# Moving pieces of two expert routings between stages, and a bias add from GpSimd to VectorE, in a two-layer transformer kernel

**Trace summary.** The page is one execution under the profiler, slowest core; times in us unless marked ns, Lnnn a source line. Parts: engine busy times, 40 slices in busy tenths (PEclk is TensorE's granted clock), DMA queues, the critical chain, the costliest instruction groups (busy, mean ns, idle before and its releaser), DMA issues. The chain is left out here.

```text
span 1890.5 us, 27425 instructions
## 1 busy us (share of the span) xinstructions
PE 1575.3 (83%) x7934; PEld 973.4 (51%) x7935; DVE 1297.3 (69%) x2558; ACT 927.1 (49%) x1722; POOL 553.0 (29%) x589
## 2 busy tenths in 40 slices
PE   5859999999997899999976797799992799962980
PEld 3432333333333456666654454699992577751760
DVE  3748888888883158888888598466664688755332
ACT  3644777777775266666653216333330455512430
POOL 5520000000000113333222000566655777001736
PEclk9987999999998999999996798899996899975995
DMA  3532223222211000000001600355564343021685
GB/s 107 173 136 72 62 73 96 92 60 59 61 35 33 1 1 1 23 23 23 23 23 45 244 1 0 104 171 171 166 151 136 100 121 118 23 85 43 189 152 178
DMA packets 103666, 159.47 MB, mean 84 GB/s; under 512 B 17485, under 2 KB 82125, under 8 KB 102861
## 3 DMA queue, kind: packets, MB, share of 16 engines
q1 hardware_dynamic: 83214, 101.96, 15.9%
q0 software_dynamic: 19200, 52.45, 11.5%
q10 hardware_dynamic: 1152, 3.81, 0.6%
HBM read 101.15 MB, written 56.62 MB: 83 GB/s over the span
## 5 line engine op out<-in xcount | busy, mean ns | idle before, releaser
L639 DVE TENSOR_REDUCE arena<-ps 128x1 f32<-128x512 f32 x512 | 323.0, 684 | 56.3 <-PE ps L431 52.9
L589 ACT ACTIVATE arena<-ps 128x512 f32<-128x512 f32 x512 | 291.4, 599 | 95.8 <-PE ps L457 85.4
L1547 POOL DMA_INDIRECT arena<-z_dram,arena x208 | 200.4, 963 | 237.3 <-DVEq L93 136.2
L457 PE MATMUL ps<-arena 99*128 99x512 bf16 x512 | 194.8, 385 | 3.7 <-DMA arena<-arena 3.6
L431 PE MATMUL ps<-arena 96*128 96x512 bf16 x512 | 181.6, 396 | 16.6 <-DMA arena<-split_dram 16.6
L1798 PE MATMUL ps<-arena 128*128 128x128 f32 x1152 | 142.0, 276 | 0.0
L1888 POOL DMA_INDIRECT arena<-y_dram,arena x128 | 126.9, 991 | 44.1 <-issue 37.6
L467 PE MATMUL ps<-arena 128*32 128x512 f32 x1024 | 136.4, 605 | 1.0 <-ACT arena L589 0.5
L1798 PEld LDWEIGHTS ps<-arena 128*128 128x128 f32 x1152 | 136.0, 193 | 0.1
L1006 PE MATMUL ps<-arena 128*128 128x256 f32 x512 | 115.4, 383 | 13.3 <-ACT arena L1105 13.3
L993 PE MATMUL ps<-arena 128*128 128x512 f32 x256 | 117.2, 612 | 9.9 <-ACT arena L1105 6.8
(11 more groups left out here) (262 smaller groups left out, 3094.5 us busy)
## 6 DMA issues: line engine op xcount, KB each, us to landing
y_dram<-arena SPq DMA_DIRECT2D x104, 256.0 KB, 2.2
arena<-split_dram SPq DMA_DIRECT2D x384, 64.0 KB, 2.3
split_dram<-arena SPq DMA_DIRECT2D x8, 1536.0 KB, 5.4
z_dram<-arena SPq DMA_DIRECT2D x16, 512.0 KB, 3.0
zT_dram<-arena SPq DMA_DIRECT2D x8, 512.0 KB
arena<-zT_dram SPq DMA_DIRECT2D x8, 512.0 KB, 7.2
arena<-in_w_gu SPq DMA_DIRECT2D x1, 4096.0 KB, 19.6
out<-arena SPq DMA_DIRECT2D x16, 256.0 KB, 2.4
```

What stands on the lines that cost most here:

```text
L457: pe.matmul(ps[:, 3 + i % 3, :], k6[0:QROWS, r, h, kt * P:(kt + 1) * P], q6[0:QROWS, r, h, :], start=True, stop=True).then_inc(s2_done, 1)
L589: act.activation(pT[:, kt % 2, h, :], ps[:, 3 + (g * 16 + c) % 3, :], ACT.Exp).then_inc(exp_done, 1)
L639: dve.tensor_reduce(nmax[:, qt, h:h + 1], ps[:, i % 3, :], AX.X, ALU.max, negate=True).then_inc(max_done, 1)
L1547: pool.indirect_dma_start(out=self.x[:, s, n, :], out_offset=None, in_=self.source, in_offset=bass.IndirectOffsetOnAxis(ap=self.d.tokens[: ...
```

**Starting point.**

- median of 3 runs: 1894.21 us (1893.02 to 1897.15)
- the profiled execution: 1892.55 us, span 1890.5 us
- busy: PE, DVE, ACT, POOL: 1575.3, 1297.3, 927.1, 553.0 us
- embedding: GpSimd add of `b_o`, 128x1024 f32 x8: 2582 ns each
- embedding: VectorE add of positions, 128x1024 f32 x8: 1227 ns each
- embedding: VectorE subtraction into bf16 (L258), 128x512 x32: 999 ns each on average
- embedding: VectorE subtraction into f32 (L256), 128x512 x32: 690 ns each

**Task.**

```python
h = tok(x)                       # embedding + positions, 16-head softmax attention, MLP, layer norms
h = h + rwkv(norm(h))            # time-mix recurrence
h = h + moe16(norm(h))           # 16 experts
h = h + linear_attn(norm(h))     # relu linear attention
h = h + moe32(norm(h))           # 32 experts

# moe16, T = 4096 rows
scores = sigmoid(x @ router.T); sc = scores + e_bias
# 2 of 4 groups by the sum of their two best, then the 4 best experts in these
tw = scores[chosen]; tw = tw / (sum(tw) + 1e-20) * 2.5       # the experts' shares
routed = sum_k tw[:, k] * mlp(expert_k, x);  out = routed + shared_mlp(x)

# moe32
routed_idx = argmax(x @ router_w.T + router_b)               # first one of equals
out = relu(relu(x @ w1[e] + b1[e]) @ w2[e] + b2[e]),  e = routed_idx
```

**Patch.** The embedding's rows (x plus the out-projection's bias, kept for the residual) are written by VectorE instead of GpSimd. In both routings the experts' block list is computed after the one-hot rows instead of among the tables, and the counting multiplies in bf16 instead of f32 (the operands are 0 and 1). The 13 operations for the shares of the first routing move from its stage to the opening of VectorE's program in the linear attention. The argmax of the second routing, six operations over all 32 tiles, becomes five operations for each batch (and one for all), in the steps of the linear attention one batch behind.

```diff
         before = take(P)
-        ones = take(P)
+        ones = take(P, BF16)
+        beforeb = take(P, BF16)
         row_of = take(1)
         countb = take(160, BF16)
...
                         ).then_inc(gathered[s * TT + t], 16)
-                    pool.wait_ge(x_ready, pair * 2 + s + 1)
-
-                    pool.tensor_tensor(H[:, bass.ds((pair * 2 + s) * TT, TT), :], xg[:, s],
-                                       b_o.unsqueeze(1).to_broadcast((P, TT, D)), ALU.add).then_inc(x_kept, 1)
         def dve_embed(dve):
...
+            def keep_rows(b, s):
+                dve.wait_ge(x_ready, b + 1)
+                dve.tensor_tensor(H[:, bass.ds(b * TT, TT), :], xg[:, s], b_o.unsqueeze(1).to_broadcast((P, TT, D)), ALU.add).then_inc(x_kept, 1)
+
             def step(b, s, last):
                 if not last:
                     add_positions(b + 1, 1 - s)
+                keep_rows(b, s)
                 for m in range(4):
                     dve.wait_ge(part0, b * 4 + m + 1)
...
                 self.place = te()
                 self.total = take(NT * E).rearrange("p (e t) -> p e t", e=E)
                 self.run = take(NT * E).rearrange("p (e t) -> p e t", e=E)
                 self.nblk = take(E)
                 self.start = take(E)
+                self.first = take(E)
                 self.slot = take(NT * K).rearrange("p (t k) -> p t k", k=K)
                 self.sloti = take(NT * K, I32).rearrange("p (t k) -> p t k", k=K)
                 self.hi = take(NT * K).rearrange("p (t k) -> p t k", k=K)
...
                 link(dve.tensor_tensor(self.start, self.start, self.nblk, ALU.subtract))
-                wide = self.wide[:, 0:N * E].rearrange("p (n e) -> p n e", e=E)
-                link(dve.tensor_tensor(wide, self.start.unsqueeze(1).to_broadcast((P, N, E)),
-                                       count[:, 0:N].unsqueeze(2).to_broadcast((P, N, E)), ALU.is_le))
-                link(dve.tensor_reduce(self.expert, wide, AX.X, ALU.add))
-                link(dve.tensor_scalar(self.expert, self.expert, -1.0, None, ALU.add))
-                link(dve.tensor_copy(self.experti, self.expert))
                 link(dve.tensor_tensor(self.run, self.run, self.total, ALU.subtract))
-                link(dve.tensor_scalar(self.start, self.start, float(P), None, ALU.mult))
-                link(dve.tensor_tensor(self.run, self.run, self.start.unsqueeze(2).to_broadcast((P, E, NT)), ALU.add))
+                link(dve.tensor_scalar(self.first, self.start, float(P), None, ALU.mult))
+                link(dve.tensor_tensor(self.run, self.run, self.first.unsqueeze(2).to_broadcast((P, E, NT)), ALU.add))
                 half = 512 // E
                 for h in range(NT // half):
...
                                       self.hi[:, tiles, :].unsqueeze(3).to_broadcast((P, G, K, N)), ALU.is_equal).then_inc(self.hot_ready, 1)
+                E = self.E
+                wide = self.wide[:, 0:N * E].rearrange("p (n e) -> p n e", e=E)
+                link(dve.tensor_tensor(wide, self.start.unsqueeze(1).to_broadcast((P, N, E)),
+                                       count[:, 0:N].unsqueeze(2).to_broadcast((P, N, E)), ALU.is_le))
+                link(dve.tensor_reduce(self.expert, wide, AX.X, ALU.add))
+                link(dve.tensor_scalar(self.expert, self.expert, -1.0, None, ALU.add))
+                link(dve.tensor_copy(self.experti, self.expert))
                 dve.wait_ge(self.listed, NT // G)
                 c = [ps[:, self.listing, x * N:(x + 1) * N] for x in range(2)]
...
                 for h in range(parts):
-                    pe.matmul(ps[:, self.within + h, :], before, flat[:, h * 512:(h + 1) * 512], start=True, stop=True)
+                    pe.matmul(ps[:, self.within + h, :], beforeb, flat[:, h * 512:(h + 1) * 512], start=True, stop=True)
                 for h in range(parts):
                     mm = pe.matmul(ps[:, self.sums + h, :], ones, flat[:, h * 512:(h + 1) * 512], start=True, stop=True)
...
-                    pe.wait_ge(lists_ready, 3)
+                    pe.wait_ge(lists_ready, 4)
                     d5.pe_count(pe, chosen5, 1)
                 down(b)
...
-            link(dve.tensor_tensor(sc, d5.logits, d5.chosen, ALU.mult))
-            link(dve.tensor_reduce(wsum, sc, AX.X, ALU.add))
-            link(dve.tensor_scalar(wsum, wsum, 1e-20, None, ALU.add))
-            link(dve.reciprocal(wsum, wsum))
-            link(dve.tensor_tensor(sc, sc, wsum.unsqueeze(2).to_broadcast((P, NT, E5)), ALU.mult))
-            link(dve.tensor_scalar(sc, sc, 2.5, None, ALU.mult))
-            wide = d5.wide[:, 0:NT * E5].rearrange("p (t e) -> p t e", e=E5)
-            for k in range(K5):
-                link(dve.scalar_tensor_tensor(out=wide, in0=d5.rank, scalar=float(k), in1=sc, op0=ALU.is_equal, op1=ALU.mult))
-                link(dve.tensor_reduce(weight[:, :, k], wide, AX.X, ALU.add))
             gated(4)
             residual_5(3)
...
+        def shares(dve):
+
+            link = lambda ins: d5.link(dve, ins)
+            share = d5.run.rearrange("p e t -> p (e t)").rearrange("p (t e) -> p t e", e=E5)
+            wide = d5.total.rearrange("p e t -> p (e t)").rearrange("p (t e) -> p t e", e=E5)
+            wsum = d5.hi[:, :, 0]
+            link(dve.tensor_tensor(share, d5.logits, d5.chosen, ALU.mult))
+            link(dve.tensor_reduce(wsum, share, AX.X, ALU.add))
+            link(dve.tensor_scalar(wsum, wsum, 1e-20, None, ALU.add))
+            link(dve.reciprocal(wsum, wsum))
+            link(dve.tensor_tensor(share, share, wsum.unsqueeze(2).to_broadcast((P, NT, E5)), ALU.mult))
+            link(dve.tensor_scalar(share, share, 2.5, None, ALU.mult))
+            for k in range(K5):
+                link(dve.scalar_tensor_tensor(out=wide, in0=d5.rank, scalar=float(k), in1=share, op0=ALU.is_equal, op1=ALU.mult))
+                link(dve.tensor_reduce(weight[:, :, k], wide, AX.X, ALU.add))
+
         def add_rows(dve, b, k, a):
...
             dve.sem_inc(added, 2 * K5 * TT)
+            shares(dve)
+            dve.tensor_scalar(rev, count[:, 0:E10], -1.0, float(E10), ALU.mult, ALU.add).then_inc(rev_ready, 1)
+            dve.wait_ge(rev_ready, 1)
             def split_bias():
...
                                   b_r10.unsqueeze(1).to_broadcast((P, TT, E10)), ALU.add).then_inc(lg10_read, 1)
+
+            def choose(b):
+
+                tiles = bass.ds(b * TT, TT)
+                shape = (P, TT, E10)
+                dve.wait_ge(lg10_read, b + 1)
+                dve.tensor_reduce(best[:, tiles], d10.logits[:, tiles, :], AX.X, ALU.max).then_inc(choice_steps, 1)
+                dve.wait_ge(choice_steps, b * 4 + 1)
+                dve.tensor_tensor(weighed, d10.logits[:, tiles, :], best[:, tiles].unsqueeze(2).to_broadcast(shape), ALU.is_equal).then_inc(choice_steps, 1)
+                dve.wait_ge(choice_steps, b * 4 + 2)
+                dve.tensor_tensor(weighed, weighed, rev.unsqueeze(1).to_broadcast(shape), ALU.mult).then_inc(choice_steps, 1)
+                dve.wait_ge(choice_steps, b * 4 + 3)
+                dve.tensor_reduce(best[:, tiles], weighed, AX.X, ALU.max).then_inc(choice_steps, 1)
+                dve.wait_ge(choice_steps, b * 4 + 4)
+                dve.tensor_tensor(d10.chosen[:, tiles, :], rev.unsqueeze(1).to_broadcast(shape), best[:, tiles].unsqueeze(2).to_broadcast(shape),
+                                  ALU.is_equal).then_inc(chosen10, 1)
             def step(b, s, ahead, behind):
                 dve.wait_ge(kv_done, b + 1)
@@ -2265,6 +2299,8 @@
                     dve.tensor_tensor(hh, ps[:, 6 + h, :].rearrange("p (t d) -> p t d", d=D), hh, ALU.add).then_inc(proj_read, 1)
                 if ahead >= 2:
                     f9.dve_norm(dve, b + 2, s, lambda: dve.wait_ge(f9.turned, b + 1))
+                if behind >= 1:
+                    choose(b - 1)
             for k in range(K5):
                 add_rows(dve, 0, k, 0)
...
             top_logits(B - 1)
+            choose(B - 1)
...
+            d10.pe_count(pe, chosen10, B)
             d10.pe_list(pe)
         def dve_route10(dve):
-            link = lambda ins: d10.link(dve, ins)
-            wide = d10.wide[:, 0:NT * E10].rearrange("p (t e) -> p t e", e=E10)
-            link(dve.tensor_reduce(best, d10.logits, AX.X, ALU.max))
-            link(dve.tensor_tensor(wide, d10.logits, best.unsqueeze(2).to_broadcast((P, NT, E10)), ALU.is_equal))
-
-            link(dve.tensor_scalar(rev, count[:, 0:E10], -1.0, float(E10), ALU.mult, ALU.add))
-            link(dve.tensor_tensor(wide, wide, rev.unsqueeze(1).to_broadcast((P, NT, E10)), ALU.mult))
-            link(dve.tensor_reduce(best, wide, AX.X, ALU.max))
-            dve.tensor_tensor(d10.chosen, rev.unsqueeze(1).to_broadcast((P, NT, E10)), best.unsqueeze(2).to_broadcast((P, NT, E10)),
-                              ALU.is_equal).then_inc(chosen10, 1)
             d10.dve_tables(dve)
             d10.dve_slots(dve)
```

(24 more changed lines are left out.)

**Forecast.** The prediction took the gain mostly from the second routing, a serial stage with VectorE in its chain: 14.8 + 2.9 + 1.6 - 0.5 - 5.5 = 13.3 us less, 1881 us, range 1875 to 1888 us.

**Outcome.** The edit saved 1.1% of the run time.

The changed kernel takes 1873.78 us (median, 1871.78 to 1875.34) against 1894.05 us; the ratio is 0.989, with a 95% interval of 0.9873 to 0.9907.

A forecast was written before the change was run, and what follows sets the result against it.

The forecast's parts named there:

- the second routing: Second routing, a serial stage with VectorE in its chain: argmax saves 4.9 us, bf16 count 4.8, block list 5.1, together 14.8.
- the choice in the steps of the linear attention: Linear attention, ahead of TensorE's masks: VectorE idles only 0.52 us, so about five steps lose 1 us each, 5 to 6 us.
- The last choice: End of the linear attention: one batch's argmax, about 1.6 us, is left there.
- the shares: Opening of the linear attention: 9 us of VectorE work, landing while it waits 10.8 us for gathered rows, costs at most 0.5 us.
- The embedding: Embedding: VectorE gains 1.23 us per batch, loses about 1.4 of stretch, second gather starts 6 us earlier; 1.6 us off.
- The first routing: First routing: TensorE's 2.40 us wait goes, bf16 count saves 1.3, block list before the final wait costs 0.8; net 2.9 us.

**Why the prediction missed its range.**

The main cause of the gain is the second routing, a stage in which VectorE's operations stand in one chain: it went from 47.29 to 30.87 us, 16.4 of the 19.7 us between the two traces, and that part was forecast to the tenth in its sum (6.5 us for the argmax, 4.8 for the count, 5.1 for the block list). With the argmax alone put back it grew by 6.33 us, with the block list alone put back by 5.05, with the f32 count alone put back by 3.31. The 1.7 us left over are mostly the f32 count's slower run in the kernel before, which the forecast's account, a quarter of the passes in bf16, did not separate: behind TensorE's 7.09 us of idle time all but its last 0.6 us ran at a granted clock of 0.50 (1.2 GHz), and VectorE waited 6.88 us; with the argmax out of that gap the first half of the same multiplies ran at 0.50 and the second at 1.00 (2.4 GHz), and the wait was 5.43 us. That the shorter gap is the reason was not tested by itself. The Trainium skill, "TensorE: Matmul & The Clock Gate", section "What's actually happening", has the throttled clock as the default that activity releases; these two waits agree with it.

**The step that failed: the choice in the steps of the linear attention.** The choice is the argmax of one batch, moved into VectorE's work of a step, ahead of the masks that VectorE puts on the products of keys and values and that TensorE takes next. The forecast was that a choice of 1.5 us delays each of about five steps by 1 us, 5 to 6 us in all. The choice takes 1.6 us and stands ahead of six steps' masks, but the middle steps last 24.87 us without it and 24.87 to 25.07 with it, 0.2 us in all. The forecast took VectorE's idle time ahead of the masks, 0.52 us, from an early step while the pipeline was still settling; the later steps have 1.05 to 1.18 us. And it took TensorE for an engine without slack there, though it waits for ScalarE further on in each step. TensorE got the masks 0.2 us late and had caught up by the next step; in the one step in which they came 0.43 us late, 0.2 us were left. With the choice done twice, its wait went to 1.85 us and four steps to 26.50 us, a fifth to 28.33 us with 3.3 us of it at a granted clock of 0.50: the room was all but used up, and the mechanism of the forecast was right only from the second choice on.

**What the choice did cost was elsewhere.** The last choice (1.6 us) was forecast. The one before it was not: it stands in the last step ahead of the final batch's norm, where VectorE's chain leads straight to the stage's end, and set that norm back by 1.3 us. From the last step's transposes to the end it took 33.20 us instead of 30.22. With the argmax put back into its own stage the linear attention was 2.98 us shorter. In all that stage cost 2.35 us, not the 7.6 us of the forecast (5.5 for the steps, 1.6 for the last choice, 0.5 for the shares). But its first step, 25.6 us instead of 26.98, brought 1.4 us that are luck and not the change's: behind a wait of 2.12 us late in that step the kernel before ran eight multiplies at a granted clock of 0.50 in 3.32 us, the changed kernel ran them at 1.00 in 1.90 us, and with only the count put back to f32 the clock was 0.50 there again. Without this luck the stage would have cost about 3.7 us, still half of the forecast; how much of it the medians hold is not known, as each kernel has one trace. Of the 6.4 us by which the traces differ from the forecast, this stage is 5.3 and the embedding 1.8, and the second experts take 1.5 back.

**The embedding was mis-sized.** Forecast was 1.6 us off; it became 3.4. The three parts were seen: the second gather starts earlier, a stretched subtraction of VectorE goes, an add of 1.23 us per batch comes. The start, up to the third batch's add of positions, brought 3.2 us. In the steady batches the two changes on VectorE nearly cancel, with the other sign than forecast: 13.13 us per batch instead of 12.91 to 13.13, in sum 0.6 us lost over four batches. The part that was missed is the last batch, worth 1.1 us: the last of GpSimd's gathers, which are issued behind its own add, took 4.42 us to land instead of 3.45 to 3.71 in the batches before, VectorE waited 1.28 us for them, and that batch took 14.21 us; with no add in front of the gathers it took 13.13. With the add alone back on GpSimd the embedding took 135.14 us instead of 130.43, 1.0 us of it a stretch at a granted clock of 0.50.

**The first routing was right.** 2.9 us were forecast, 3.3 came. The change removes 14.7 us of VectorE's work ahead of the one-hot rows and gains only TensorE's stall of 2.40 us and the count's 1.3 (1.34 measured with the f32 count put back), less the 0.7 us by which VectorE, with the block list now behind the one-hot rows, comes too late at the stage's end; the shared MLP keeps TensorE busy nearly without gaps. Of the two pieces the block list removes the stall: put back alone it brings 1.66 us of it back, and the shares put back alone leave the stage at 133.14 us against 133.11. That their home in the linear attention costs little held in the whole, if not in the place: the stage's start up to its first step took 52.94 us with them and 52.15 without, 0.8 us where at most 0.5 was forecast, but the whole stage took 261.23 and 261.20 us.

What is open: the second experts' stage varied between 105.4 and 112.1 us over traces in which its code is the same. In the three long ones (111.8 to 112.1 us) the granted clock was 0.87 to 0.88 on average and TensorE was busy for 92 us, in the changed kernel (106.7 us) 0.93 and 87 us; what set the clock was not tried. The kernel before had the shortest of all, 105.4 us at 0.90, so the clock is not the whole of it. This spread is as large as several of the effects above, which are therefore read from the stages, with one trace of each kernel. The first routing's 0.7 us of lateness at its end was not measured by itself, as its last multiplies varied by 0.8 us with the clock.

**What to carry to other kernels.**

Take the slack of a software-pipelined loop from a step in its middle, and follow the late signal one wait further: a consumer that starts without slack may meet another wait right behind it. Then look at the loop's last rounds by themselves, since work that is free in the middle lies on the path there. In a stage that is one engine's chain every microsecond taken out counts in full, and a result that is only needed by the next stage belongs in front of the chain's final wait; in a stage whose other engine hardly idles, moving 9 us of work away gained nothing. And before a difference of a microsecond or two between two traces is given a cause, compare the granted clock of the same stretch in both.

**What the runs showed of the hardware.**

A tensor_tensor of VectorE with both inputs in SBUF took 2.08 to 2.11 us instead of 0.69 when it came while GpSimd's add of 128x1024 was running, once in each of the seven batches in which that add ran beside it, and 0.69 us in all of them once GpSimd had no add. One batch of the kernel before:

```profile
91.05 0.69 DVE L256 TENSOR_TENSOR arena<-arena 128x512 f32<-128x512 f32 x1
91.40 2.56 POOL L225 TENSOR_TENSOR arena<-arena 128x1024 f32 x1 [4.23 <-DVE arena L249]
...
92.44 2.08 DVE L258 TENSOR_TENSOR arena<-arena 128x512 bf16<-128x512 f32 x1 [0.70 <-ACT arena L286]
```

The add ran from 91.40 to 93.96 us and the subtraction from 92.44 to 94.52: it ended 0.6 us after the add, as if it had done its own 0.69 us only then. The operation ahead of it, started at 91.05 before the add, kept its 0.69. The Trainium skill, "SBUF — State Buffer", section "SBUF: two separate sides", calls the port pair of the two engines "an exclusive lock, not a bandwidth split", held for a whole instruction by the one that starts first; both of VectorE's rows agree with it.

The granted clock took two values in every trace, 0.50 and 1.00, and the same multiplies met them differently in different runs. Eight multiplies of the linear attention's first step (L2091, in the changed kernel L2106) took 3.32 us at 0.50 in the kernel before and 1.90 us at 1.00 in the changed one; the sixteen of the embedding's last batch took 8.84 us with 3.3 us at 0.50, and 7.14 us at 1.00 throughout; the last eight of the first routing 1.98 us at 0.70 on average and 1.17 us at 1.00.
